# Two heads' products in a row and TensorE's other pieces in odd steps, in the packed attentions

## The diff under test

In even steps TensorE now does only the two products of the head; all other pieces are moved into odd steps, behind that step's product. So the products of heads j and j + 1 (j even) follow each other with nothing in between. The dependent copies on ScalarE and VectorE move with them. Layer 1's results are turned at step 15 and copied at step 0 of the next window (before: 12 and 13), and `sums_copy` gets a fifth place, so that the first sums of a batch and the turning of the batch before don't share one. In layer 3 the placed rows are turned at step 9 of one window earlier than before (step 13), and `turned_packed` and `norm_packed` become two buffers each; the statistics and the normalisation of a batch run one window earlier than before, and the normalised rows are turned back in step 13 of the window after. On GpSimd, layer 1's work is put in another order, and layer 2's start has another semaphore for the same wait.

```diff
-SCHEDULE1 = Schedule(place_k=0, project_k=2, turn=(6, 7), values=9, place_q_first=11, place_k_first=14, result=12)
-SCHEDULE3 = Schedule(place_k=1, project_k=3, turn=(6, 7), values=9, place_q_first=11, place_k_first=10, result=15)
+
+    def __init__(self, second_q, second_k, project_q, project_k, turn, values, first_q, first_k, result):
+        self.second_q, self.second_k, self.project_q, self.project_k = second_q, second_k, project_q, project_k
+        self.turn, self.values, self.first_q, self.first_k, self.result = turn, values, first_q, first_k, result
+
+
+SCHEDULE1 = Schedule(second_q=(1, 2), second_k=(1, 3), project_q=(3, 4, 5), project_k=(5, 6, 7), turn=((7, 8), (9, 10)),
+                     values=(11, 12), first_q=(13, 14), first_k=(13, 14), result=(15, 0))
+SCHEDULE3 = Schedule(second_q=(1, 2), second_k=(1, 3), project_q=(3, 4, 5), project_k=(5, 6, 7), turn=((7, 8), (9, 10)),
+                     values=(11, 12), first_q=(13, 14), first_k=(11, 12), result=(15, 0))
+SQUARES = (9, 11)
+PLACED_ROWS, TURNED_BACK, HEADS = (9, 10), (13, 14), (13, 14)
 AHEAD, BEHIND = 5, 2
-PLACE_Q, PROJECT_Q = 0, 2
 TURN_MAXIMA = (9, 1)
...
-                    if following and j == PLACE_Q:
-                        if ahead or third:
-                            pe.wait_ge(s.q_ready, 2 * (n + 1) + 1)
-                        put("q", 1, upper)
-                    if following and j == when.place_k:
-                        if third and late:
-                            pe.wait_ge(s.x_added, n - 1)
-                        pe.wait_ge(s.k_ready, 2 * (n + 1) + 1)
-                        put("k", 1, lower)
-                    if ahead and j == PROJECT_Q:
-                        pe.wait_ge(s.in_ready, n + 3)
-                        if following:
-                            pe.wait_ge(s.q_ready, 2 * (n + 1) + 2)
-                        pe.matmul(upper[:, 0:D], w_q, source_q(at(2)), start=True, stop=True).then_inc(s.q_projected, 1)
-                    if ahead and j == when.project_k:
-                        pe.wait_ge(s.in_ready, n + 3)
-                        if following:
-                            pe.wait_ge(s.k_ready, 2 * (n + 1) + 2)
-                        elif third and late:
-                            pe.wait_ge(s.x_added, n - 1)
-                        pe.matmul(lower[:, 0:D], w_k, keys_in[u], start=True, stop=True).then_inc(s.k_projected, 1)
-                    if core and j == TURN_MAXIMA[1]:
-                        after(pe, s.sums_copied, PACKS * n - 1)
-                        turn_maxima(n, 1)
-                    if following and j == TURN_MAXIMA[0]:
-                        if core:
-                            pe.wait_ge(s.sums_copied, PACKS * n + 1)
-                        turn_maxima(n + 1, 0)
...
+                    if following and j == when.second_q[0]:
+                        pe.wait_ge(s.q_ready, 2 * (n + 1) + 1)
+                        put("q", 1, upper)
+                    if following and j == when.second_k[0]:
+                        pe.wait_ge(s.k_ready, 2 * (n + 1) + 1)
+                        if late:
+                            pe.wait_ge(s.x_added, n - 1)
+                        elif third and ahead:
+                            pe.wait_ge(s.in_ready, n + 3)
+                        put("k", 1, lower)
+                    if ahead and j == when.project_q[0]:
+                        pe.wait_ge(s.in_ready, n + 3)
+                        if following:
+                            pe.wait_ge(s.q_ready, 2 * (n + 1) + 2)
+                        elif third and fourth:
+                            pe.wait_ge(s.turned_copied, i + 5)
+                        pe.matmul(upper[:, 0:D], w_q, source_q(at(2)), start=True, stop=True).then_inc(s.q_projected, 1)
+                    if ahead and j == when.project_k[0]:
+                        pe.wait_ge(s.in_ready, n + 3)
+                        if following:
+                            pe.wait_ge(s.k_ready, 2 * (n + 1) + 2)
+                        pe.matmul(lower[:, 0:D], w_k, keys_in[u], start=True, stop=True).then_inc(s.k_projected, 1)
                     for unit in range(UNITS):
-                        if carry and j == when.turn[unit]:
+                        if carry and j == when.turn[unit][0]:
...
                             for g in range(PACKS):
-                                last = pe.transpose(side[unit][:, g * P:(g + 1) * P], sums_copy[:, g, unit * P:(unit + 1) * P],
-                                                    ident[:, :])
+                                last = pe.transpose(side[unit][:, g * P:(g + 1) * P],
+                                                    sums_copy[:, sums_place(g, 1 - u), unit * P:(unit + 1) * P], ident[:, :])
                             last.then_inc(s.sums_turned, 1)
-                    if following and j == when.values:
+                    if third and fifth and j == PLACED_ROWS[0]:
+                        pe.wait_ge(s.placed, 2 * (i + 6))
                         if carry:
+                            pe.wait_ge(s.heads_taken, heads_taken(third, n - 1, 1))
+                        elif ahead:
+                            pe.wait_ge(s.q_low, n + 3)
+                        else:
+                            after(pe, s.turned_copied, i + 5)
+                        for m in range(4):
+                            last = pe.transpose(upper[:, m * P:(m + 1) * P], placed_packed[:, m // 2, m % 2 * P:(m % 2 + 1) * P], ident[:, :])
+                        last.then_inc(s.turned, 1)
+                    if core and j == TURN_MAXIMA[1]:
+                        after(pe, s.sums_copied, PACKS * n - 1)
+                        turn_maxima(n, 1)
+                    if following and j == TURN_MAXIMA[0]:
+                        if core:
+                            pe.wait_ge(s.sums_copied, PACKS * n + 1)
+                        turn_maxima(n + 1, 0)
+                    if following and j == when.values[0]:
+                        if third and fifth:
+                            pe.wait_ge(s.turned_copied, i + 6)
+                        elif carry:
...
-                    if ahead and j == when.place_q_first:
+                    if ahead and j == when.first_q[0]:
                         pe.wait_ge(s.q_low, n + 3)
                         if following:
                             pe.wait_ge(s.v_taken, n + 2)
+                        elif third and fifth:
+                            pe.wait_ge(s.turned_copied, i + 6)
                         put("q", 0, upper)
-                    if carry and not third and j == when.result:
+                    if ahead and j == when.first_k[0]:
+                        pe.wait_ge(s.k_low, n + 3)
+                        if carry:
+                            pe.wait_ge(s.heads_taken, heads_taken(third, n))
+                        put("k", 0, lower)
+                    if carry and not third and j == when.result[0]:
                         pe.wait_ge(s.heads_ready, UNITS * n)
+                        if ahead:
+                            pe.wait_ge(s.k_ready, 2 * (n + 2) + 1)
                         for m in range(2):
                             for unit in range(UNITS):
                                 last = pe.transpose(lower[:, (2 * m + unit) * P:(2 * m + unit + 1) * P],
                                                     heads_out[unit][:, m * P:(m + 1) * P], ident[:, :])
                         last.then_inc(s.result, 1)
-                    if ahead and j == when.place_k_first:
-                        pe.wait_ge(s.k_low, n + 3)
-                        if carry:
-                            pe.wait_ge(*((s.heads_taken, heads_taken(1, n)) if third else (s.x_added, n)))
-                        put("k", 0, lower)
-                    if third and coming and j == 13:
-                        pe.wait_ge(s.rows_normed, i + 4)
-                        if ahead:
-                            pe.wait_ge(s.k_ready, 2 * (n + 2) + 1)
-                        elif carry:
-                            pe.wait_ge(s.heads_taken, heads_taken(1, n))
-                        for k in range(4):
-                            last = pe.transpose(lower[:, k * P:(k + 1) * P], norm_packed[:, k // 2, k % 2 * P:(k % 2 + 1) * P], ident[:, :])
-                        last.then_inc(s.turned_back, 1)
-                    if third and fourth and j == 13:
-                        pe.wait_ge(s.placed, 2 * (i + 5))
-                        if ahead:
-                            pe.wait_ge(s.q_ready, 2 * (n + 2) + 1)
-                        elif following:
-                            pe.wait_ge(s.v_taken, n + 2)
-                        for k in range(4):
-                            last = pe.transpose(upper[:, k * P:(k + 1) * P], placed_packed[:, k // 2, k % 2 * P:(k % 2 + 1) * P], ident[:, :])
-                        last.then_inc(s.turned, 1)
-                    if third and carry and j == 13:
+                    if third and carry and j == HEADS[0]:
...
```

(98 more changed lines are left out.)

123 lines of the change are left out of this document (45 added, 78 removed).

## What the kernel has to compute

```python
# layer 1
q = jnp.einsum('oc,bct->bot', Wq, x) + bq[None, :, None]
k = jnp.einsum('oc,bct->bot', Wk, kv) + bk[None, :, None]
v = jnp.einsum('oc,bct->bot', Wv, kv) + bv[None, :, None]
...
attn = jax.nn.softmax(attn, axis=-1)
mean = jnp.einsum('bhqk,bhkd->bhqd', attn, v)
ex2 = jnp.einsum('bhqk,bhkd->bhqd', attn, v * v)
std = jnp.sqrt(jax.nn.relu(ex2 - mean * mean))
...
out = (xn * std + mean) * mask.astype(x.dtype)
...
# layer 3
q = jnp.transpose(zt_prev + pos_enc(C, Tq, zt_prev.dtype)[None], (0, 2, 1))
kv = jnp.transpose(za + pos_enc(C, Tk, za.dtype)[None], (0, 2, 1))
q = layer_norm(q, ln_q_g, ln_q_b)
kv = layer_norm(kv, ln_kv_g, ln_kv_b)
...
attn = jnp.einsum('bhqd,bhkd->bhqk', Q, K) / math.sqrt(DH)
ctx = jnp.einsum('bhqk,bhkd->bhqd', jax.nn.softmax(attn, axis=-1), V)
...
y = ctx @ Wo
r = y + q
```

## The kernel as it stood

| | us |
|---|---|
| median of 3 runs (2582.61 to 2608.5) | 2585.89 |
| the profiled execution | 2597.26 |
| its span | 2595.5 |

### One profiled run, no edit

The page is one execution under the profiler, slowest core; times in us unless marked ns, Lnnn a source line. Parts: engine busy times, 40 slices in busy tenths (PEclk is TensorE's granted clock), DMA queues, the critical chain, the costliest instruction groups (busy, mean ns, idle before and its releaser), DMA issues. The chain is left out here.

```text
span 2595.5 us, 53248 instructions
## 1 busy us (share of the span) xinstructions
PE 2261.8 (87%) x17289; PEld 1802.1 (69%) x17289; DVE 1783.5 (69%) x4693; ACT 1481.9 (57%) x4021; POOL 718.5 (28%) x1041
## 2 busy tenths in 40 slices
PE   4999999995999999979788885899998787888896
PEld 3898989984989899969655553566665784555553
DVE  5666666667666666666577775888886654777746
ACT  2554545553555555557366765677777553666656
POOL 2111111111111111020245442666665104333200
PEclk7999999997999999989799997999999895999978
DMA  4100011000000100010000001000000000000000
GB/s 118 22 21 22 21 22 54 22 21 21 8 23 13 22 21 21 1 33 0 7 10 8 10 5 66 7 0 5 16 15 10 4 5 7 9 8 8 3 3 32
DMA packets 72941, 47.12 MB, mean 18 GB/s; under 512 B 29232, under 2 KB 71601, under 8 KB 72753
## 3 DMA queue, kind: packets, MB, share of 16 engines
q1 hardware_dynamic: 72752, 44.62, 6.5%
HBM read 41.45 MB, written 2.10 MB: 17 GB/s over the span
## 5 line engine op out<-in xcount | busy, mean ns | idle before, releaser
L1725 DVE TENSOR_REDUCE maxima<-bank 128x2 f32<-128x512 f32 x512 | 343.6, 684 | 176.3 <-PE bank L934 174.3
L1405 ACT ACTIVATE probs_t<-bank 128x512 f32<-128x512 f32 x512 | 292.0, 600 | 73.0 <-PE bank L925 68.3
L1281 ACT ACTIVATE wide_probs_t<-bank 128x256 f32<-128x256 f32 x256 | 98.5, 385 | 310.5 <-PE bank L814 308.3
L2047 POOL TENSOR_TENSOR wide_columns<-wide_pair_columns,zero 128x8 f32<-128x8 f32 x16 | 4.4, 278 | 861.4 <-DVE x L1622 816.5
L925 PE MATMUL bank<-q_packed,k_packed 32*128 32x256 f32 x1024 | 209.3, 351 | 31.3 <-ACT probs_t L1405 31.1
L1286 ACT ACTIVATE wide_probs<-bank,wide_neg_max 128x129 f32<-128x129 f32 x512 | 184.1, 365 | 84.7 <-DVE wide_neg_max L1592 80.4
L934 PE MATMUL bank<-k_packed,q_packed 32*128 32x256 f32 x1024 | 209.5, 352 | 8.3 <-DVE k_packed L1738 5.0
L1293 ACT ACTIVATE wide_heads_high<-bank,wide_columns 128x128 fp32r<-128x128 f32 x512 | 160.3, 365 | 96.6 <-PE bank L826 95.3
L925 PEld LDWEIGHTS bank<-q_packed,k_packed 32*128 32x128 f32 x1024 | 127.2, 200 | 120.7 <-ACT probs_t L1405 62.5
L1597 DVE RECIPROCAL wide_inverse<-wide_sums 128x2 f32<-128x2 f32 x256 | 42.5, 166 | 224.6 <-ACT wide_probs L1286 224.6
L1611 DVE SCALAR_TENSOR_TENSOR wide_heads_low<-bank,wide_columns,wide_heads_high 128x128 fp32r<-128x128 f32 x512 | 155.1, 344 | 40.9 <-ACT wide_heads_high L1293 35.5
(11 more groups left out here) (296 smaller groups left out, 6900.5 us busy)
## 6 DMA issues: line engine op xcount, KB each, us to landing
cn<-in_ctx SPq DMA_DIRECT2D x48, 128.0 KB, 2.0
wide_pair_weights<-in_L_xattn_wq SPq DMA_DIRECT2D x16, 256.0 KB, 2.9
wide_pair_weights<-in_L_xattn_wk SPq DMA_DIRECT2D x16, 256.0 KB, 3.3
wide_pair_weights<-in_L_xattn_wv SPq DMA_DIRECT2D x16, 256.0 KB, 3.8
wide_pair_weights<-in_L_xattn_wo SPq DMA_DIRECT2D x16, 256.0 KB, 3.6
q_packed<-max_rows SPq DMA_DIRECT2D x256, 4.0 KB
wide_ctx_rows<-in_ctx SPq DMA_DIRECT2D x4, 512.0 KB, 5.3
x<-in_x SPq DMA_DIRECT2D x4, 512.0 KB, 6.3
```

The costliest lines, as they stand in the source:

```text
L1405: act.activation(probs_t[j % 8][:, :], shifted_bank[j % 2][:, :], ACT.Exp, bias=0.0).then_inc(s.exp_ready, 1)
L1725: dve.tensor_reduce(maxima[pack // 2][:, b, pack % 2, :], head_scores[packed_scores(1 - u, j)][:, :].rearrange("p (a k) -> p a k", a=UNITS ...
```

## Expected

TensorE was taken as nearest to full in both packed attentions (44.28 and 43.83 of 50 us). 16 windows times 2.0 plus 13 times 3.0, about 70 us, less 15 us, gave 2531 us, range 2490 to 2575.

## Measured

Run time went down by 2.4%.

| | before | after |
|---|---|---|
| median, us | 2585.61 (4 runs) | 2528.89 (4 runs, 2519.86 to 2535.39) |
| ratio to before, 95% interval | | 0.9761 (0.9729 to 0.9792) |
| span of the profiled execution, us | 2595.5 | 2533.7 |
| layer 1: first to last turning of results (15 windows) | 280.0 | 259.0 |
| last turning of layer 1 to the first turning back of rows in layer 3 | 540.2 | 539.9 |

The account below looks back on a forecast made before the run.

Parts of the forecast that it names:

- The step on running side by side: Both packed attentions: two successive heads cost what one does, saving 0.43 us a pair; 2 to 3 more pairs, 1.0 us a window.
- what the prediction feared as the way to a slower kernel: Both exponentials stand between pairs, engines wait in turn: 0.8 us a window, about 2610 us; slower by over 1% given 0.07.
- The step on idle time: Layer 1 windows: pieces gathered behind a pair cover about 1.0 us of TensorE's 2.2 us idle time a window.
- the expected 2.0 us a window: Layer 1: a window falls from 19.3 to 17.3 us, through more pairs and covered idle time, about 1.0 us each.
- The step on layer 3's rows: Layer 3: part of the wait for normalised rows (24.0 us in 11 waits) goes, 1.0 us a window.
- the 39 that were counted: Layer 3's windows: 13 times 3.0 us, the same 2.0 us as layer 1 plus 1.0 us of the wait for normalised rows.
- The deduction for the ends: 15 us taken off the gain for end windows and work that becomes bound by the chain of scores, exponential and maxima.
- 32 us counted for layer 1: Layer 1's share of the gain: 16 windows times 2.0 us.

## Afterwards

### Why the prediction was right in its total, and wrong in most of its terms

**The main cause.** The kernel was predicted at 2531 us and took 2528.89. What made it faster is TensorE's time on the heads' products, and it is the lone products that cost it. A head's two products between two 128-row pieces hold TensorE for 0.43 us; two heads in a row hold it for 0.67 us even when both use the same 32-partition groups, and for 0.44 to 0.51 us when they use four different ones and nothing holds the second back. In two windows of layer 1 that follow each other the products fell from 6.43 to 5.10 and 5.51 us, the other pieces from 10.43 to 10.25 and 10.39, and the window from 19.33 to 17.85 and 18.42.

Three measurements show it. With both heads of each pair put on the same groups in the old and in the new kernel, so that none run side by side, a window of layer 1 still went from 19.3 us in the old order to 18.3 in the new. With only the pieces of steps 0 and 2 of the old kernel moved behind the following head's products, and their copies one step later, which made two more pairs, it took 2573.1 us where the old kernel took 2597.77 beside it (ratio 0.9916); the stretch of the window around those pairs shrank by 0.84 us at full clock, and the one window of layer 1 that ran wholly at full clock took 18.84 us instead of 19.3. With a small matmul put between the heads of four or five pairs of the new kernel, and nothing else touched, it took 2603.34 us (1.0028). A window grew at full clock from 19.6 to 20.9 us in layer 3 and from 18.1 to 19.5 or 19.7 in layer 1. The small matmuls' own time, 0.34 us each, is as much as that growth, so the growth alone shows nothing of the heads; but with that time counted apart, the heads' products in layer 1 were back at 6.46 us.

The lower clock has its part too. In layer 3 a window at full clock went from 20.9 to 19.6 us, by an estimate some 20 us over 15 windows; the rest of layer 3's 28.2 us goes at least in part with windows of the old kernel at a granted 0.92, which the new one didn't have in its steady part.

In a run of like matmuls the starts lie 0.12 us apart, and where the stream goes from 128-row pieces to 32-row products or back, 0.20 to 0.23. The Trainium skill, TensorEngine Tiling (Array Packing), Tiling Modes, states that changing the tiling mode drains TensorE, and not changing the tile; the trace agrees, with some 0.1 us at either end of a run of products. In the windows laid side by side, eleven such runs became eight. By an estimate from these distances, three runs fewer at some 0.2 us are 0.6 of the 0.9 to 1.3 us. The rest is not the same price paid less often: in one step of the old order a wait for the packed k fell between the head's two products, so that this lone head took 0.92 us beside the wait and not 0.43, and the new order has no such step.

```profile
1406.08 0.50 PE L925 MATMUL bank<-q_packed,k_packed 32*128 32x256 f32 x2
1406.82 0.49 PE L934 MATMUL bank<-k_packed,q_packed 32*128 32x256 f32 x2 [0.24 <-DVE k_packed L1738]
1407.24 0.38 PE L912 MATMUL bank<-q_high,place 128*128 128x256 f32 x1
```

**The step on running side by side was wrong as a cause.** The prediction said that a pair costs what one head does, since four partition groups work side by side, and priced each new pair at 0.43 us. The saving of 0.43 us was of the right size (0.42 measured), but its reading was not: about 0.19 of it comes from standing in a row at all, and 0.23 from the different groups. And the second part hardly reached the end. Six of the window's eight pairs ran side by side, about the 2 to 3 more that were counted. With both heads of every pair on the same groups the new kernel's layer 1 windows took 18.3 instead of 18.1 us, and the old kernel's stayed at 19.3: TensorE's waits shrank by as much as its products grew (2.47 to 1.91 us in the old one). The same page of the Trainium skill, in the same section, states that different tiles work in parallel; the trace agrees, with four starts within 0.02 us, but parallel work ahead of a wait is not time. The other two pairs took 1.00 and 1.03 us: their second head started 0.49 and 0.45 us after the first, in one of them 0.05 us after the end of the exponential that frees its bank. This is what the prediction feared as the way to a slower kernel, and it cost some 0.5 us in each of two pairs instead of turning the sign.

**The step on idle time failed.** The prediction expected pieces gathered behind a pair to cover 1.0 of 2.2 us of TensorE's waits. They went from 2.47 to 2.50 us. The old ones (0.91 us for an exponential, 0.69 for VectorE's heads) gave place to new ones (1.23 us for VectorE's copy of the values, 0.81 for a row of maxima, 0.46 for k). The first of them is real money: with that copy put ahead of the step's row maximum the kernel took 2496.53 us (ratio 0.9619), and a window 17.05 instead of 18.1 us. So the expected 2.0 us a window were 1.2: nothing from the waits, and more than the 1.0 counted for pairs from the products (0.9 to 1.3 us) and the other pieces (0.04 to 0.2).

**The step on layer 3's rows named the right wait and the wrong remedy.** The prediction counted 1.0 us a window for the earlier normalisation. The wait for normalised rows did go, from 22.1 us over layer 3's windows to none. But with the rows handled one window later again, and the rest as changed, the kernel took 2533.04 us (0.9753) and the wait stayed away (0.2 us in 200 us of steady windows). GpSimd's chain takes 8.7 us; it fits since TensorE now reaches step 13 some 8.9 us after the statistics instead of 6.6, and 1.9 us of the difference are waits for VectorE. So that wait gave place to others, and was not time of its own. Layer 3's windows gained 28.2 us and not the 39 that were counted.

**The deduction for the ends had the wrong sign.** The prediction took 15 us off for end windows. Layer 3's fill became 13.9 us shorter. With the rows later again it took 73.6 us, so that in these two profiles the earlier rows are worth 4 us of it. The granted clock in the fill was 0.65 before, 0.73 after and 0.72 with the later rows. Two kernels that keep the earlier rows took 77.0 us at 0.66 (both heads of a pair on the same groups) and 80.2 at 0.65 (the small matmuls), so the clock may be much of the gain; that is argued and not shown. What remains of the 13.9 us was not taken apart.

The total was right by luck, because these cancel: 32 us counted for layer 1 against 19.8, 39 against 28.2 for layer 3's windows, and 15 off against 13.9 gained.

### What to carry to other kernels

Where small products of few partitions are scattered among full-height ones, count the changes between the two kinds and bring the products together, two or more in a row; the gain comes from fewer changes, and whether they also run side by side may not matter. Price a shortened piece by whether a wait follows it at once: what stands just ahead of a wait is free already. Then look for the hand-over that repeats in every window, as one copy made 1.1 us earlier on its engine gave more than half as much again as the whole rearrangement of 16 steps.

### What the runs showed of the hardware that was not expected

TensorE's granted clock fell to its lower level (1.2 GHz) for stretches in the middle of the steady windows in some kernels and not in others, while TensorE was busy 86 to 95% of the time. Over 1320 to 1520 us it was granted 0.99 in the kernel before and 1.00 after, but 0.90 with the small matmuls and 0.91 with two pairs more in the old order. In layer 3 it was the kernel before that had it, in several windows (22.3 us at 0.92 beside 20.9 at 1.00), and the kernel after did not have it in its steady windows. With two pairs more in the old order, layer 1:

```profile
1320.00:1520.00 200.00, 171.77 (x1640) 106.68 (x1636) 150.91 (x356) 129.86 (x268) 95.43 (x190) 0.91 0.03 9
```

Here a stretch of the lower clock fell in nearly every window, and ate more than the 0.84 us that the edit saved there: the windows took 20.2 us, and the one without it 18.84. So a profile's total and its windows can disagree about an edit, and windows are to be compared only where the clock is the same. What makes the clock fall in one order and not in the other was not tried.
